# A stencil along tokens: two products with a matrix, or row-shifting transfers and a sum on GpSimd

## The diff under test

The matrix `lap`, its two products, the `hi` and `lo` split of `xt` ahead of them and the semaphore `lap_done` go. As soon as `xt` of a sequence is made, SyncE issues four SBUF transfers into the space of the old halves: 127 rows into `above`, shifted down by one, 127 rows into `below`, shifted up by one, and one row each for the reflected ends. GpSimd adds the two into `xt`, and VectorE mixes that in where it mixed in the product. The term -2y moves into the bias table `qb`. `load_x` is issued at slot 15 and not at slot 13. Counts of the splits go from three to two per pair.

```diff
--- before.py
+++ after.py
@@ -47,10 +47,10 @@
 
 
 STEADY = dict(pen=0, hid=0, score=1, split_x=(3, 5), pt=(3, 5), pool=(4, 6), turn=(5, 7), down=(6, 8),
-              up=(7, 9), norm=(8, 10), x2=(9, 11), hi2=(10, 12), lo2=(11, 13), lap=(12, 14), split_xT=15,
-              load_bias=(5, 9), load_down=(6, 8), load_up=(6, 9), load_gain=(8, 11), load_xT=9, load_x=13)
+              up=(7, 9), norm=(8, 10), x2=(9, 11), hi2=(10, 12), lo2=(11, 13), mix=(12, 14), split_xT=15,
+              load_bias=(5, 9), load_down=(6, 8), load_up=(6, 9), load_gain=(8, 11), load_xT=9, load_x=15)
 OPENING = dict(pen=0, hid=0, score=1, split_x=(0, 1), pt=(1, 3), pool=(1, 5), turn=(4, 7), down=(6, 7),
-               up=(6, 10), norm=(10, 11), x2=(11, 11), hi2=(11, 13), lo2=(13, 13), lap=(14, 15),
+               up=(6, 10), norm=(10, 11), x2=(11, 11), hi2=(11, 13), lo2=(13, 13), mix=(14, 15),
                load_bias=(6, 13), load_down=(10, 14), load_up=(10, 14), load_gain=(15, 19), load_xT=15,
                load_x=22)
 OPENING_SLOTS = 26
@@ -117,6 +117,7 @@
         ya = sb("ya", [P, 2, D])
         scratch = [sb("scratch0", [P, 2 * D], F32R), sb("scratch1", [P, 2 * D], F32R)]
         wide_hi, wide_lo = [a[:, 0:D] for a in scratch], [a[:, D:2 * D] for a in scratch]
+        above, below = ([a[:, i * D:(i + 1) * D].bitcast(F32) for a in scratch] for i in range(2))
         xT_hi = scratch[0][:, :].rearrange("p (c n) -> p c n", c=DC)
         side_hi = sb("side_hi", [P, P], F32R)
         side_lo = sb("side_lo", [P, P], F32R)
...
@@ -243,11 +245,15 @@
                 need(sp, down_done, 2 * s)
                 sp.dma_start(xT_v, xT[:, bass.ds(s * TOK, TOK)].rearrange("(c p) n -> p c n", p=P)).then_inc(xT_in, 16)
 
+            def shift_rows(s, j):
+
+                need(sp, x2_made, 2 * s + j + 1)
+                for dst, to, src in ((above[j], slice(1, P), slice(0, P - 1)), (above[j], slice(0, 1), slice(1, 2)),
+                                     (below[j], slice(0, P - 1), slice(1, P)), (below[j], slice(P - 1, P), slice(P - 2, P - 1))):
+                    sp.dma_start(dst[to, :], xt[src, j, :]).then_inc(shifted[j], 16)
+
             def load_x(s):
-                for j in range(2):
-                    need(sp, wide_lo_made[j], 3 * s)
-                need(sp, u_made, 2 * s)
-                need(sp, nb_made, 2 * s)
+                need(sp, x3_made, 2 * s)
                 sp.dma_start(xt[:, :, :], x[bass.ds(2 * s, 2)].rearrange("j p n -> p j n")).then_inc(x_in, 16)
 
             def load_down(e, j, k):
...
@@ -346,11 +352,14 @@
                     if more and t == at["load_down"][1]:
                         load_down(e2, 0, 2 * s + 2)
                     if more and t == at["load_up"][1]:
-                        load_up(e2, 0, 3 * s + 2)
+                        load_up(e2, 0, 2 * s + 2)
                     if more and t == at["load_bias"][1]:
                         load_biases(e2, 0, 2 * s + 2)
                     if more and t == at["load_gain"][1]:
                         load_gain(e2, 0, 2 * s + 2)
+                    for j in range(2 if front else 0):
+                        if t == at["x2"][j]:
+                            shift_rows(s, j)
                     if more and t == at["load_x"]:
                         load_x(s + 1)
                     if front and not mlp and t in EARLY_LOAD:
...
@@ -465,6 +461,12 @@
                         if t == at["x2"][j]:
                             need(pool, x2_made, k + 1)
                             pool.tensor_tensor(ya[:, j, 1:D - 1], xt[:, j, 0:D - 2], xt[:, j, 2:D], ALU.add).then_inc(nb_made, 1)
+                        if t == at["lo2"][j]:
+                            need(pool, shifted[j], 64 * (s + 1))
+                            need(pool, u_made, k + 1)
+                            need(pool, nb_made, k + 1)
+                            need(pool, edge_made, k + 1)
+                            pool.tensor_tensor(xt[:, j, :], above[j], below[j], ALU.add).then_inc(rows_made, 1)
                     if front and not mlp and t in EARLY_AT:
                         split_w2_lo(EARLY_AT[t])
                     if first and t in LATE_AT:
...
@@ -545,16 +547,13 @@
                         if t == at["hi2"][j]:
 
                             need(act, x2_made, k + 1)
-                            need(act, up_done, k + 1)
-                            act.copy(wide_hi[j], xt[:, j, :]).then_inc(wide_hi_made[j], 1)
-
                             if isinstance(k, int) and k == 0:
                                 act.wait_ge(tab, TAB_OPS)
                             act.activation(x3[:, j, :], xt[:, j, :], ACT.Identity, bias=qb[:, bass.ds(k, 1)],
                                            scale=nzr[:, bass.ds(k, 1)]).then_inc(q_made, 1)
                     if mlp and more and t == at["split_xT"]:
 
-                        need(act, lap_done, 2 * s + 1)
+                        need(act, rows_made, 2 * s + 1)
                         need(act, xT_in, 16 * (s + 1))
                         act.copy(xT_hi, xT_v).then_inc(xT_hi_made, 1)
                     if front and not mlp and t in EARLY_AT:
...
@@ -751,18 +751,17 @@
                             dve.tensor_scalar(ya[:, j, 0:D:D - 1], xt[:, j, 1:D - 1:D - 3], 2.0, None,
                                               ALU.mult).then_inc(edge_made, 1)
                         if t == at["lo2"][j]:
-                            split_wide_lo(xt[:, j, :], j, 3 * s + 2)
                             need(dve, q_made, k + 1)
                             dve.tensor_tensor(x3[:, j, :], x3[:, j, :], xt[:, j, :], ALU.mult).then_inc(u_made, 1)
-                        if t == at["lap"][j]:
+                        if t == at["mix"][j]:
                             need(dve, u_made, k + 1)
                             need(dve, edge_made, k + 1)
                             need(dve, nb_made, k + 1)
                             dve.scalar_tensor_tensor(x3[:, j, :], ya[:, j, :], zx[:, bass.ds(k, 1)], x3[:, j, :],
                                                      ALU.mult, ALU.add).then_inc(v_made, 1)
                             need(dve, v_made, k + 1)
-                            need(dve, lap_done, k + 1)
-                            dve.scalar_tensor_tensor(x3[:, j, :], wide_of(j, mlp), zy[:, bass.ds(k, 1)], x3[:, j, :],
+                            need(dve, rows_made, k + 1)
+                            dve.scalar_tensor_tensor(x3[:, j, :], xt[:, j, :], zy[:, bass.ds(k, 1)], x3[:, j, :],
                                                      ALU.mult, ALU.add).then_inc(x3_made, 1)
                     if mlp and more and t == at["split_xT"]:
                         need(dve, xT_hi_made, s)
...
@@ -909,18 +908,7 @@
                             need(pe, x1_made, k + 2)
                         else:
                             need(pe, y_made, k)
-                        split_product(wide_of(j, mlp), j, 4 * s + 2 + j, 3 * s + 1, up_done)
-                    if t == at["lap"][j]:
-                        if not mlp:
-                            need(pe, y_made, k + 1)
-                        elif j == 0:
-                            need(pe, y_made, k + 2)
-                        else:
-                            need(pe, x3_made, k)
-                        need(pe, wide_hi_made[j], 3 * s + 3)
-                        pe.matmul(wide_of(j, mlp), lap[:, :], wide_hi[j], start=True, stop=False)
-                        need(pe, wide_lo_made[j], 3 * s + 3)
-                        pe.matmul(wide_of(j, mlp), lap[:, :], wide_lo[j], start=False, stop=True).then_inc(lap_done, 1)
+                        split_product(wide_of(j, mlp), j, 4 * s + 2 + j, 2 * s + 1, up_done)
 
             def step(p, front, mlp):
                 s = p + 1
...
```

More of the change, by code:

```diff
@@ L150, in build @@
         before = sb("before", [P, P], BF16)
-        lap = sb("lap", [P, P], F32R)
         cols = sb("cols", [P, HC + 2])
@@ L225, in build @@
         nb_made, q_made, u_made = sem("nb_made"), sem("q_made"), sem("u_made")
-        v_made, lap_done, x3_made = sem("v_made"), sem("lap_done"), sem("x3_made")
+        v_made, x3_made = sem("v_made"), sem("x3_made")
+        shifted = [sem("shifted0"), sem("shifted1")]
+        rows_made = sem("rows_made")
         x3T_done, x3T_hi_made, x3T_lo_made = sem("x3T_done"), sem("x3T_hi_made"), sem("x3T_lo_made")
@@ L340, in step @@
                     if front and mlp and t == at["load_up"][0]:
-                        load_up(e1, 1, 3 * s + 2)
+                        load_up(e1, 1, 2 * s + 2)
                     if front and mlp and t == at["load_gain"][0]:
@@ L405, in _ @@
             fill(before[:, :], 0.0)
-            lap_raw = ya[:, 0, 0:P]
-            fill(lap_raw, 0.0)
             fill(half[:, :], -0.5)
-            pool.wait_ge(masks_made, 5)
+            pool.wait_ge(masks_made, 4)
             def mark(tile, value, base, step_p, step_f, op, n=P):
@@ L417, in _ @@
```

(19 more changed lines are left out.)

## The program it belongs to

```python
x = x + L0(x)   # tanh scores, masked softmax over tokens, pooled
x = x + L1(x)   # adapter picked per sequence: 512 -> 128 -> 512, layer norm

def L2(y, zX, zY, zR):          # zX, zY, zR: one scalar per sequence
    yp_x = pad(y, features, 1, reflect)
    lap_x = yp_x[:, :, :-2] - 2.0 * y + yp_x[:, :, 2:]
    yp_y = pad(y, tokens, 1, reflect)
    lap_y = yp_y[:, :-2, :] - 2.0 * y + yp_y[:, 2:, :]
    return zX * lap_x + zY * lap_y + zR * y * (1.0 - y)
x = x + L2(x)

x = x + L3(x)   # gelu(x W1 + b1), 512 -> 2048; then W2 and an expert's We, 2048 -> 512
```

## Where the time went without the edit

| what | before |
|---|---|
| time, median of 3 | 929.03 us |
| span of the profiled execution | 928.2 us |
| its own time | not listed apart from the runs: 927.98, 929.03, 930.13 us |
| TensorE matmul busy | 887.6 us (96%) |
| VectorE busy | 692.9 us (75%) |
| ScalarE busy | 406.3 us (44%) |
| GpSimd busy | 226.6 us (24%) |
| chain that ended last | PE 89%, DVE 4%, issue 2%, SPq 2% |
| DMA packets | 139,144, of them 114,548 under 2 KB; 110.92 MB |
| mean DMA rate, SyncE's queue's share of the 16 DMA engines | 120 GB/s, 40.8% |

### Profiler output for the unedited kernel

One profiled execution on the slowest core, in us unless ns is written; L12 is line 12 of the kernel. 1 busy time (PEld: TensorE's weight loads), 2 busy tenths in 40 slices (PEclk: granted clock), 3 DMA queues, 4 the chain that ended last, 5 costly groups with the idle time before them and its releaser, 6 DMA issues.

```text
span 928.2 us, 18778 instructions
## 1 busy us (share of the span) xinstructions
PE 887.6 (96%) x5624; PEld 799.2 (86%) x5624; DVE 692.9 (75%) x1514; ACT 406.3 (44%) x824; POOL 226.6 (24%) x226
## 2 busy tenths in 40 slices
PE   5198899999999999999999999999999999999998
PEld 3087799999989999999999999999999999999987
DVE  5879868779586876958687696877769687776833
ACT  3455454434445443444544345354534535353321
POOL 2727222131312213131221303122120312212110
PEclk8679999999999999999999999999999999999999
DMA  7927425244352533524252343426335342623100
GB/s 221 316 69 207 129 81 161 89 114 146 85 158 75 157 96 105 156 85 157 69 164 93 100 156 92 147 73 167 94 93 161 96 140 80 158 96 93 59 19 23
DMA packets 139144, 110.92 MB, mean 120 GB/s; under 512 B 13556, under 2 KB 114548, under 8 KB 139124
## 3 DMA queue, kind: packets, MB, share of 16 engines
q1 hardware_dynamic: 139124, 110.69, 40.8%
HBM read 102.26 MB, written 8.39 MB: 119 GB/s over the span
## 4 chain that ended last, share of the span: by engine, by line
PE 89%; DVE 4%; issue 2%; SPq 2%; DMA 1%; POOL 1%; ACT 1%; DVEq 0%; POOLq 0%
PE h_ps L808 38%; PE acc L825 36%; PE small L902 3%; PE sc L860 2%; PE turn L833 2%; PE wide L842 1%; PE wide L840 1%; PE wide L844 1%; PE wide L923 1%; PE wide L921 1%; PE wide L833 1%; PE sc L875 1%; DMA w2e_raw<-in_we 1%; DVE w_lo L626 1%; DMA w2e_raw<-in_ub 1%
## 5 line engine op out<-in xcount | busy, mean ns | idle before, releaser
L500 ACT ACTIVATE h_ps<-h_ps,cols 128x256 f32<-128x256 f32 x256 | 114.7, 448 | 430.0 <-PE h_ps L808 429.8
L687 DVE CAST h_hi<-h_ps 128x256 fp32r<-128x256 f32 x256 | 108.6, 424 | 183.9 <-ACT h_ps L500 178.6
L825 PE MATMUL acc<-w2e_hi,h_hi 128*128 128x512 f32 x512 | 212.5, 415 | 0.1
L825 PE MATMUL acc<-w2e_lo,h_hi 128*128 128x512 f32 x512 | 201.3, 393 | 0.0
L825 PE MATMUL acc<-w2e_hi,h_lo 128*128 128x512 f32 x512 | 200.7, 392 | 0.0
L808 PEld LDWEIGHTS h_ps<-x3T_hi,w_hi 128*128 128x128 f32 x1024 | 156.7, 190 | 21.1 <-DVE w_lo L626 1.1
L808 PE MATMUL h_ps<-x3T_lo,w_hi 128*128 128x256 f32 x1024 | 165.3, 284 | 0.0
L808 PE MATMUL h_ps<-x3T_hi,w_lo 128*128 128x256 f32 x1024 | 165.1, 284 | 0.0
L808 PE MATMUL h_ps<-x3T_hi,w_hi 128*128 128x256 f32 x1024 | 164.3, 283 | 0.8 <-DVE w_lo L626 0.8
L808 PEld LDWEIGHTS h_ps<-x3T_lo,w_hi 128*128 128x128 f32 x1024 | 141.8, 192 | 0.0
L808 PEld LDWEIGHTS h_ps<-x3T_hi,w_lo 128*128 128x128 f32 x1024 | 141.6, 192 | 0.0
(11 more groups left out here) (135 smaller groups left out, 1132.0 us busy)
## 6 DMA issues: line engine op xcount, KB each, us to landing
w2e_raw<-in_we SPq DMA_DIRECT2D x256, 128.0 KB, 2.4
xt<-in_x SPq DMA_DIRECT2D x16, 512.0 KB, 3.5
out_x<-res SPq DMA_DIRECT2D x32, 256.0 KB, 2.1
ub_sb<-in_ub SPq DMA_DIRECT2D x31, 256.0 KB, 4.0
lnb_sb<-in_lnb SPq DMA_DIRECT2D x31, 256.0 KB, 5.4
dw_sb<-in_dw SPq DMA_DIRECT2D x31, 256.0 KB, 3.4
uw_sb<-in_uw SPq DMA_DIRECT2D x31, 256.0 KB, 4.9
lng_sb<-in_lng SPq DMA_DIRECT2D x31, 256.0 KB, 3.9
```

Source lines behind the costliest of these rows:

```text
L500: act.activation(h_slot(t), h_slot(t), ACT.Gelu, bias=b1_sb[:, t:t + 1]).then_inc(gelu_made, 1)
L687: dve.tensor_copy(h_hi[:, t % 2, :], h_slot(t)).then_inc(h_hi_made, 1)
L825: last = pe.matmul(acc[j][:, :], v[:, t % 2, j * P:(j + 1) * P], w[:, t, cols], start=(t == 0 and i == 0), stop=(t == HC - 1 and i == 2))
```

## A guess before measuring

TensorE was taken to bound the steady steps, now waiting for transfers on one DMA engine. 15 steps growing 37 us (555) plus about 30 for the opening, on 929, gave 1514, stated as 1510 us, range 1370 to 1640.

## Measured

Slower: a run takes 60.9% more time than it did.

The changed kernel takes 1494.92 us (median of 4 runs, 1493.2 to 1497.05) where the kernel before takes 929.05 us: a ratio of 1.609 (95% interval 1.607 to 1.611), 566 us more.

A forecast was written before the change was run, and what follows sets the result against it.

The forecast's parts named there:

- The products are worth little, 0.94 us a pair: Steady steps: the removed stencil products hold TensorE 0.47 us a sequence, 0.94 us a pair, about 14 us over 15 steps.
- One engine carries all 260 KB, 11.2 us each, 45 us for a pair: Shifting transfers: 127 is prime, so each runs on one DMA engine, 11.2 us; four a pair queue for 45 us.
- x3 is ready 54 us after the first x2: Steady step: x3 is ready about 54 us after the first x2, where it took 16.2 us before.
- the 5 us for the other loads' shares: Steady step: other loads' shares lie between the four big transfers on the one engine, an estimated 5 us.
- the 4 us for landing, sum and mix: Steady step, after the transfers: landing, GpSimd's sum and the last mix add some 4 us.
- Each step grows by 37 us, 555 us in 15 steps: Steady steps: each grows by 54 − 16 − 1 = 37 us, 15 × 37 = 555 us.
- The opening pays about 30: Kernel opening: it takes about 30 us longer, added to the 555 us of the steps.
- In all 1510 us, 1370 to 1640: Whole kernel: 929 + 585 gives 1514, stated as 1510 us, range 1370 to 1640; slower given 0.83.
- The other side: 912 us if the rows were spread over all engines: Whole kernel: transfers land in about 3 us, sums fit before their mix, 912 us; faster given 0.15.
- the 3 us expected of a shorter opening: Kernel opening, in the 912 us case: some 3 us less, beside the 14 us of removed products.

## Looking back

### Why the prediction was right, and which terms were off

**Main cause.** The kernel became 566 us slower because each shifting transfer has 127 rows, a prime number, and so runs on one of the 16 DMA engines. While they ran, the mean busy share of the engines was 0.07 (1/16 is 0.0625) at 26 GB/s, and the small packets that a transfer leaves number one for each of them. The four of a pair take about 44 us, TensorE can't turn `x3` until they have landed and are added, and a steady step grows from 54.4 us to 90.3 us. With each shift cut into 112 and 15 rows and nothing else changed, the kernel took 946.3 us and not 1494.9. With the cut at 122 and 5 rows, where two engines share the large part, it took 1151.6 us.

**Point by point.**

- *The products are worth little, 0.94 us a pair.* The size stands by the trace of the kernel before, but in the changed kernel nothing of it is seen. Even in forms that spread over all engines it came through only in part: with whole 128-row transfers, which shift nothing, and a later mix a step was 54.0 us, 0.4 below the 54.4 before.
- *One engine carries all 260 KB, 11.2 us each, 45 us for a pair.* Right. The second sequence's two transfers took 22.0 us, 11.0 each with the shares of other loads among them; by its 2 KB packets of 84 ns one alone is 10.7 us. The Trainium skill, "DMA: Bandwidth & Descriptors", section "Why a DMA increments its semaphore by 16 and not by 1", says that the number of engines divides the number of rows. The windows of the changed kernel agree, with a share of 0.07, and so do the 11.55 us between the sums with 122 rows on two engines. The size was in part luck: 20.9 GB/s an engine, from a stretch in which 16 worked at once, gives 12.4 us, and the reason for taking 11.2, that most packets there were small, was not tested.
- *x3 is ready 54 us after the first x2.* In the step read, the first `x2` is made at 759.6 us and the last mix ends at 810.3 us: 51 us. The 45 us for the transfers, the 5 us for the other loads' shares and the 4 us for landing, sum and mix were 3 us too many together.
- *Each step grows by 37 us, 555 us in 15 steps.* The steps and the last MLP grew by 532.5 us, 35.5 each. Of this 34.4 us is the first step, 466.8 us are the 13 steps from the second on (90.33 - 54.42 = 35.9 each), and 31.3 us are what is left to the end. That is 22 us less than forecast. A term that the sum lacked works against it: after idling 13.7 us TensorE had a lower clock, granted 0.58 of full speed, and six matmuls took 2.65 us for 1.39.
- *The opening pays about 30.* The MLP's first matmul came at 80.56 us in place of 49.92, 30.6 us later.
- *In all 1510 us, 1370 to 1640.* Measured 1494.9. The terms add up to 1514, which was put at 1510. The difference of 15 us is the slightly oversized term of the step.
- *The other side: 912 us if the rows were spread over all engines.* With the rows spread over the engines by a 112 + 15 cut it is 946.3 us, not 912. This step failed: it took for granted that GpSimd's sum comes before the mix that needs it. In that kernel VectorE waited 2.48 us for the sum in the step read, the splits of the MLP stood behind that wait, and TensorE waited 1.69 us, 27.9 us over the run. With the mix one of a step's 16 slots later these waits were 11.5 us and the time 930.8 us. Of what was left then, 7.8 us went when whole transfers, 4 a pair, stood in for the 12. The mix took 1.26 us in place of 0.74 us beside GpSimd's sum. Neither came from a term of the forecast, and how they share the rest was not separated. Of the 3 us expected of a shorter opening less than 1 us came (117.80 us in place of 118.65 to the matmuls that open the second steady step).

So the direction, the mechanism and the size of the main term were right; the alternative was priced too low by 34 us, though it bears on nothing that happened.

### What to carry to other kernels

Before a tile is shifted by one partition through a transfer, look at the number of rows that is left: 127 rows put 260 KB on one engine for 11 us, and 112 + 15 rows move the same bytes over 16 and 15 engines. An even number is not enough: 122 + 5 rows got 2 and 5 engines, and that kernel was still 222 us slower than the kernel before. The sign in a profile is a wait for a transfer while the mean DMA share is near 1/16. And an engine off the path that is asked to wait in its own program order holds back all that stands behind it: a mix moved by one slot was worth 14 to 16 us here.

### What the runs showed of the hardware that was not expected

SyncE is held while it issues transfers to the one busy engine. Its issue instructions of the shifts took 3.0 us in the median and up to 10.0 us, where with 112 and 15 rows they took 0.59 us (rows of the two kernels, by their line: duration in ns, min/median/max).

```profile
L253 SPq DMA_DIRECT2D scratch<-xt x128: 613/3018/10013, 30.7 to 1417.5; - x128
```

```profile
L256 SPq DMA_DIRECT2D scratch<-xt x192: 534/589/1289, 30.9 to 892.5; - x192
```

Loads that come later in SyncE's program, such as the experts' weights, are so issued late as well. ScalarE waited 207.2 us in all for them in the changed kernel and 0.3 us with 112 and 15 rows; the row shows the changed kernel's (engine, line, what it waited for, us in total, times, longest).

```profile
ACT w2e_hi L491 <- DMA w2e_raw<-in_we: 207.2, 15, 15.3
```

One engine moved 23.6 GB/s of the shifts over 22.0 us, with shares of other loads beside them, and 26 GB/s were moved in all in the window of 9 us. That is more than the 20.9 GB/s that each of 16 reached together from 37 to 42 us in the kernel before.

A single row of 2 KB was not left on one engine: each of the 64 went as 16 packets of 128 bytes.
